# Attention's first key and query parts and its last normalisation, moved across the borders of its stage

## The diff under test

- The identity matrix and `raw` outlive their stages. The projection, behind the store of its last keys, loads the raw rows of the first pair.
- For the first pair ACT makes only the two high parts, and VectorE makes the low parts from the raw rows; POOL begins with its memsets. The twelve transfers go out head by head, with a semaphore per head, and TensorE waits for three of them before each head. The step rows, the second pair's raw rows and its parts are issued later.
- The last block's trip of the sums, its normalisation on POOL and the store of the last pair are done in the merge stage, between its first loads. Merge's first input is waited for by halves, its rows of `x` are loaded two chunks ahead in the loop, not one, and TensorE does not wait for merge's constants.

```diff
@@ -226,6 +226,10 @@
 
             chunks(sync, chunk)
             store_k(NCH - 1, 1, NCH // 2 - 1)
+            for s_stored in (*s_qs, *s_ks):
+                sync.wait_ge(s_stored, (NCH // 2) * 16)
+            for o, src in enumerate((kT_s, qT_s)):
+                sync.dma_start(raw[:, o:o + 1, :], src[0:P, 0:1, :]).then_inc(s_in, 16)
             for s_stored in (*s_qs, *s_ks, *s_vs):
                 sync.wait_ge(s_stored, (NCH // 2) * 16 + 16)
...
+class End:
+
+
+    def __init__(self, nc, ctx):
+        m = Space(nc, ctx, "end")
+        self.oT = m.sb("oT", [P, 2, S])
+        self.pv_out, self.sum_out = ([m.sb(f"{name}{o}", [P, CH]) for o in range(2)] for name in ("pv_out", "sum_out"))
+        self.some_sums, self.all_sums = m.sb("some_sums", [P, 2, 16]), m.sb("all_sums", [P, 16])
+        self.some_recips, self.recip = m.sb("some_recips", [P, 16]), m.sb("recip", [P, CH])
+        self.s_sums_out = m.sem("sums_evacuated")
+        self.s_sd, self.s_ss = m.sems("sums_stored", 2), m.sem("sums_spread")
+        self.s_added, self.s_rec = m.sem("sums_added"), m.sem("reciprocal")
+        self.s_rd, self.s_rb = m.sem("recips_stored"), m.sem("recips_in")
+        self.s_out = m.sem("oT_written")
+        self.s_o = m.sems("oT_stored", 2)
+
+
+def attend(nc, s_mark, s_pe0, s_top, end, ident, raw, s_in, qT_s, kT_s, v_s, qkv_max, o_inv, diag_in, tri_in, step_q, step_k, rows_s, sums_s, recip_s, oT_s):
 
...
         def _(sync):
-            for dst, src in ((ident, ident_in), (diag16, diag_in), (tri, tri_in)):
-                sync.dma_start(dst[:, :], src).then_inc(s_const, 16)
+            for dst, src in ((diag16, diag_in), (tri, tri_in)):
+                sync.dma_start(dst[:, :], src).then_inc(s_fill, 16)
 
             def load_raw(n):
                 b, g = n // G, n % G
-                if n > 0:
-                    wait_apart(sync, s_split, n * 4)
+                wait_apart(sync, s_split, n * 4)
+                if n == 1:
+                    wait_apart(sync, s_lo, 2)
                 for o, src in enumerate((kT_s, qT_s)):
                     sync.dma_start(raw[:, o:o + 1, :], src[b * P:(b + 1) * P, g:g + 1, :]).then_inc(s_in, 16)
 
@@ -784,19 +801,23 @@
                 wait_apart(sync, s_out, done)
                 sync.dma_start(oT_s[b * P:(b + 1) * P, g:g + 1, :], oT[:, n % 2:n % 2 + 1, :]).then_inc(s_o[n % 2], 16)
 
-            for n in range(2):
-                load_raw(n)
-                if n == 0:
-                    load_v(0)
-                    load_v(1)
-                    for buf in kq:
-                        sync.dma_start(buf[QK + 2:QK_ROWS, 1, :, :], step_q).then_inc(s_fill, 16)
-                        sync.dma_start(buf[QK:QK_ROWS, 0, :, :], step_k).then_inc(s_fill, 16)
-                load_parts(n)
-            load_raw(2)
+            load_v(0)
+            load_v(1)
+            wait_apart(sync, s_lo, 2)
+            for j in range(4):
+                for r, (k_part, q_part) in enumerate(((0, 2), (1, 2), (0, 3))):
+                    sync.dma_start(kq[0][r * HD:(r + 1) * HD, :, j, :],
+                                   hi_lo[j * HD:(j + 1) * HD, k_part:q_part + 1:q_part - k_part, :]).then_inc(s_head[j], 16)
+            sync.sem_inc(s_qk[0], 12 * 16)
+            load_raw(1)
+            for buf in kq:
+                sync.dma_start(buf[QK + 2:QK_ROWS, 1, :, :], step_q).then_inc(s_fill, 16)
+                sync.dma_start(buf[QK:QK_ROWS, 0, :, :], step_k).then_inc(s_fill, 16)
             load_max_rows(0, 32)
             wait_apart(sync, s_init, 5)
             sync.dma_start(sums_s[0], sum_out[0][0:P:HD, :]).then_inc(s_sd[0], 16)
+            load_parts(1)
+            load_raw(2)
 
             for blk in range(BLOCKS):
                 n = blk // 2
@@ -815,14 +836,11 @@
                 store_recips(blk)
                 load_recips(blk)
                 store_first_sums(blk)
-            spread_sums(BLOCKS)
-            store_recips(BLOCKS)
-            load_recips(BLOCKS)
-            store_oT(PAIRS - 1, BLOCKS + 3)
             sync.wait_ge(s_in, PAIRS * 32)
             for o in range(2):
-                sync.wait_ge(s_o[o], PAIRS * 8)
                 sync.wait_ge(s_v[o], PAIRS * 8)
+            sync.wait_ge(s_rb, BLOCKS * 16 + 16)
+            sync.wait_ge(s_o[0], PAIRS * 8)
...
@@ -843,8 +861,6 @@
                 pool.wait_ge(s_rb, blk * 16 + 16)
                 pool.tensor_tensor(oT[:, n % 2, half * CH:(half + 1) * CH], pv_out[half][:, :], recip[:, :], ALU.mult).then_inc(s_out, 1)
 
-            low_part(0, 0)
-            low_part(0, 1)
             pool.memset(probT[:, 1, :, :, :], 0.0).then_inc(s_init, 1)
             pool.memset(pair_sum[:, 2:4, :, :], 1.0).then_inc(s_init, 1)
             pool.memset(pv_out[0][:, :], 0.0).then_inc(s_init, 1)
@@ -866,7 +882,6 @@
                     if p == 1:
                         normalise(blk)
             normalise(BLOCKS)
-            normalise(BLOCKS + 1)
 
         @block.vector
         def _(dve):
@@ -918,6 +933,11 @@
                 dve.wait_ge(s_added, blk + 1)
                 dve.reciprocal(some_recips[:, :], all_sums[:, :]).then_inc(s_rec, 1)
 
+            dve.wait_ge(s_scale, 2)
+            for o in range(2):
+                dve.wait_ge(s_split, 2 * o + 2)
+                dve.scalar_tensor_tensor(hi_lo[:, 2 * o + 1, :], raw[:, o, :], sc[:, 8 + o:9 + o], hi_lo[:, 2 * o, :],
+                                         ALU.mult, ALU.subtract).then_inc(s_lo, 1)
             for head in range(4):
...
@@ -937,7 +957,6 @@
                             split_max_rows(place[blk, "maxima"], blk + 1)
                         if p == 3 and n == 1:
                             reciprocals(blk)
-            reciprocals(BLOCKS)
 
         @block.scalar
...
-            for n in range(2):
-                act.wait_ge(s_in, n * 32 + 32)
-                if n == 1:
-                    act.wait_ge(s_lo, 2)
-                    act.wait_ge(s_qk[0], 12 * 16)
-                for o in range(2):
-                    split(n, o, 0)
-                    split(n, o, 1)
+            act.wait_ge(s_in, 32)
+            for o in range(2):
+                act.activation(hi_lo[:, 2 * o, :], raw[:, o, :], ACT.Identity, scale=sc[:, 8 + o:9 + o]).then_inc(s_split, 2)
+            act.wait_ge(s_in, 2 * 32)
+            act.wait_ge(s_lo, 2)
+            for s_parts in s_head:
+                act.wait_ge(s_parts, 3 * 16)
+            for o in range(2):
+                split(1, o, 0)
+                split(1, o, 1)
             act.wait_ge(s_init, 5)
             for blk in range(BLOCKS):
                 for p in range(4):
...
             pe.sem_inc(s_pv, 1)
-            pe.wait_ge(s_const, 3 * 16)
             pe.wait_ge(s_scale, 1)
             spread_max(pe, "pe", qkv_max[:, :], 3, tops, acc, ident, ones, s_pe0, s_top, NCH + 3)
 
@@ -1057,15 +1077,15 @@
                                          start=(p % 2 == 0), stop=(p % 2 == 1))
                 last.then_inc(s_sum, 1)
 
-            pe.wait_ge(s_qk[0], 12 * 16)
             for head in range(4):
+                pe.wait_ge(s_head[head], 3 * 16)
                 for n in range(8):
                     make_scores(head * 8 + n, 0, head, n)
             turn_maxima(32, 0)
             for head in range(2):
                 for n in range(8):
...
@@ -1151,18 +1173,55 @@
                 sync.sem_inc(s_mark, 1)
                 sync.dma_start(xs[:, q * CT:(q + 1) * CT, :], x[bass.ds(n % NCH * CH, CH), :].rearrange("(t p) d -> p t d", p=P)).then_inc(s_x[q], 16)
 
-            load_oT(0, 0)
+            def last_sums_stored():
+                sync.wait_ge(end.s_sums_out, blocks * 2 + 1)
+                sync.dma_start(sums_s[1], end.sum_out[1][0:P:HD, :]).then_inc(end.s_sd[1], 16)
+
+            def last_sums_spread():
+                for o in range(2):
+                    sync.wait_ge(end.s_sd[o], blocks * 16 + 16)
+                sync.sem_inc(s_mark, 1)
+                sync.dma_start(end.some_sums[:, :, :], sums_s.rearrange("o j (a c) -> (j a) o c", c=16)).then_inc(end.s_ss, 16)
+
+            def last_recips_stored():
+                sync.wait_ge(end.s_rec, blocks + 1)
+                sync.sem_inc(s_mark, 1)
+                sync.dma_start(recip_s.rearrange("j (a c) -> (j a) c", c=16), end.some_recips[:, :]).then_inc(end.s_rd, 16)
+
+            def last_recips_in():
+                sync.wait_ge(end.s_out, blocks + 2)
+                sync.wait_ge(end.s_rd, blocks * 16 + 16)
+                sync.sem_inc(s_mark, 1)
+                sync.dma_start(end.recip[:, :], recip_s.unsqueeze(1).broadcast_to([4, HD, CH])).then_inc(end.s_rb, 16)
+
+            def last_oT_stored():
+                n = pairs - 1
+                sync.wait_ge(end.s_out, blocks + 3)
+                sync.sem_inc(s_mark, 1)
+                sync.dma_start(oT_s[n // G * P:(n // G + 1) * P, n % G:n % G + 1, :], end.oT[:, n % 2:n % 2 + 1, :]).then_inc(end.s_o[n % 2], 16)
+
+            for half in range(2):
```

(77 more changed lines are left out.)

## What the kernel has to compute

```python
q, k, v = layernorm(x) @ Wq + bq, ctx @ Wk + bk, ctx @ Wv + bv      # 16 heads of 32
logits = q @ k.T / sqrt(32) + log(tril * 1e-9 + 1e-9)                # per head, 1024 x 1024
x = x + softmax(logits) @ v @ Wo + bo
h = quantize16(gelu(quantize16(layernorm(x)) @ quantize8(W_in) + b_in))
out = x + h @ quantize8(W_out) + b_out
```

## The kernel as it stood

| what | us |
|---|---|
| measured, median of 3 (lowest to highest) | 3581.16 (3581.12 to 3582.08) |
| profiled execution, its own time | 3580.61 |
| its span | 3578.8 |
| PE busy | 3402.0 (95%) |
| VectorE's last operation of the projection begins | 587.81 |
| first instruction of the attention stage | 590.42 |
| first instruction of the merge stage | 2398.15 |

### Profiler output for the unedited kernel

How to read it: one execution, slowest core, us unless ns; L and a number is a source line. 1 busy time by engine, 2 the same in 40 slices (tenths; PEclk the granted TensorE clock), 3 DMA queues, 4 the chain that set the end, 5 groups by cost and what they waited for, 6 DMA issues and landing times. The chain is left out here.

```text
span 3578.8 us, 54827 instructions
## 1 busy us (share of the span) xinstructions
PE 3402.0 (95%) x19242; PEld 1384.1 (39%) x19242; DVE 2510.4 (70%) x4050; ACT 2150.2 (60%) x2525; POOL 1656.2 (46%) x810
## 2 busy tenths in 40 slices
PE   6999996999999999999999999969869999799999
PEld 3444442233333333333333333324434444344444
DVE  7777774777777777777777777718754444467775
ACT  3444442577777777777777777646645555566664
POOL 0000001587887887887887887766641111100000
PEclk8999997899999999999999999989989999899999
DMA  5444544232332322322323323127854544566553
GB/s 198 162 173 165 178 149 118 67 88 67 89 83 71 91 77 76 91 71 82 91 66 87 89 64 92 47 91 281 291 193 195 199 188 176 234 245 241 233 211 117
DMA packets 218326, 494.60 MB, mean 138 GB/s; under 512 B 46306, under 2 KB 80226, under 8 KB 191338
## 3 DMA queue, kind: packets, MB, share of 16 engines
q1 hardware_dynamic: 205088, 441.92, 37.4%
q10 hardware_dynamic: 13056, 50.33, 3.5%
HBM read 255.18 MB, written 186.67 MB: 123 GB/s over the span
## 5 line engine op out<-in xcount | busy, mean ns | idle before, releaser
L896 DVE TENSOR_REDUCE p_half_max<-p_scores 128x1 f32<-128x512 f32 x2048 | 1287.1, 685 | 376.1 <-PE p_scores L1017 361.3
L862 POOL TENSOR_TENSOR p_pair_sum<-p_probT 128x1024 f32<-128x1024 f32 x512 | 1205.5, 2363 | 348.0 <-ACT p_probT L983 347.7
L983 ACT ACTIVATE p_probT<-p_scoresT 128x1024 f32<-128x1024 f32 x1024 | 1008.1, 1024 | 321.8 <-PE p_scoresT L1039 215.8
L1017 PE MATMUL p_scores<-p_kq 96*128 96x512 f16 x2048 | 700.2, 387 | 22.2 <-DMA p_kq<-p_hi_lo 22.0
L1036 PE MATMUL p_scoresT<-p_kq 106*128 106x512 f16 x2048 | 640.9, 379 | 5.4 <-ACT p_probT L983 5.3
L1045 PE MATMUL p_acc<-p_probT,p_v 128*32 128x512 f32 x4112 | 506.7, 599 | 0.0
L1017 PEld LDWEIGHTS p_scores<-p_kq 96*128 96x128 f16 x2048 | 190.4, 97 | 595.9 <-DVE p_half_max L896 342.4
L1453 PE MATMUL p_acc<-p_hi,all_win 128*128 128x512 f16 x1024 | 389.8, 381 | 12.6 <-POOL p_lo L1358 12.6
L1453 PE MATMUL p_acc<-p_lo,all_win 128*128 128x512 f16 x1024 | 389.6, 380 | 0.0
L1404 DVE TENSOR_REDUCE p_high<-p_g 128x1 f32<-128x2048 f32 x64 | 146.3, 2286 | 247.0 <-ACT p_g L1435 247.0
L1435 ACT ACTIVATE p_g<-p_acc,p_b_in,p_alpha 128x512 f32<-128x512 f32 x256 | 194.0, 778 | 173.9 <-PE p_acc L1453 173.8
(11 more groups left out here) (187 smaller groups left out, 4302.4 us busy)
## 6 DMA issues: line engine op xcount, KB each, us to landing
h_s<-p_g SPq DMA_DIRECT2D x64, 1024.0 KB, 3.9
p_h<-h_s SPq DMA_DIRECT2D x64, 1024.0 KB, 8.2
p_kq<-p_hi_lo SPq DMA_DIRECT2D x384, 128.0 KB, 2.4
p_x<-x SPq DMA_DIRECT2D x33, 1024.0 KB, 8.9
p_oT<-oT_s SPq DMA_DIRECT2D x36, 512.0 KB, 4.6
p_raw<-xnT_s SPq DMA_DIRECT2D x17, 1024.0 KB, 6.6
p_recip<-recip_s SPq DMA_DIRECT2D x65, 256.0 KB
p_ctx<-ctxT SPq DMA_DIRECT2D x16, 1024.0 KB, 6.9
```

The costliest lines, as they stand in the source:

```text
L862: pool.tensor_tensor(pair_sum[:, p, j:j + 2, :], probT[:, p % 2, j:j + 2, 0, :], probT[:, p % 2, j:j + 2, 1, :], ALU.add).then_inc(s_pre, 2)
L896: dve.tensor_reduce(half_max[:, par, j * 4 + n // 2, n % 2:n % 2 + 1], scores[:, u % 3, :], axis=AX.X, op=ALU.max, negate=True).then_inc(s ...
L983: act.activation(probT[:, p % 2, j, :, :], scoresT[:, j % 2, :, :], ACT.Exp).then_inc(s_exp, 1)
L1017: pe.matmul(scores[:, u % 3, :], kq[par][0:QK, 1, j, (blk % 2 * 4 + qt) * P:(blk % 2 * 4 + qt + 1) * P], kq[par][0:QK, 0, j, half * CH:(ha ...
```

## A guess before measuring

The prediction placed the gain in TensorE's idle time at attention's two ends, its steady loop unchanged: 11.5 us at the start plus 13 at the end, 24.5 us in sum, giving 3556.5 us, range 3550 to 3563 us.

## Timing with the edit

New time over old: 0.995, so faster.

| | before | after |
|---|---|---|
| median of 6 runs each, us | 3581.14 (3579.16 to 3582.08) | 3562.99 (3560.90 to 3565.28) |
| ratio to before, 95% interval | | 0.995 (0.9937 to 0.9963) |
| profiled execution, its own time | 3580.61 | 3565.28 |
| span | 3578.8 | 3563.3 |
| PE busy | 3402.0 (95%) | 3407.3 (96%) |

The kernel is 18.2 us faster where 24.6 were forecast, and its median lies at the very top of the forecast range. The profiled execution of the changed kernel is the slowest of its six, so the traces differ by 15.5 us only.

What follows compares the result with a forecast made beforehand.

Steps and rivals of the forecast that it cites:

- an earlier scale: Start of attention: the identity lies ready, so PE's small product no longer waits for the constants; about 3.0 us off.
- raw rows already there: Start of attention: raw rows load under the projection's last stores, so ACT's first split comes near 594.6 us, against 598.10.
- quicker splits: Start of attention: two high parts on ACT and two low parts on DVE end near 598.5 us, against 604.6.
- three transfers in place of twelve: Start of attention: PE needs only three transfers, 2.0 us issue plus about 4.5 to land; starts near 605, against 617.28.
- 12 us, less up to 2: Start of attention: total gain 12 us, less up to 2 if POOL's memsets slow DVE's low parts; summed as 11.5.
- attention's blocks as untouched: Attention's steady loop: nothing inside it is changed; the change acts only where TensorE idles before and after it.
- its way to a slower kernel: Both loops: reordered SyncE queue holds loads behind moved waits, adding lag each round, to about 3595 us; chance of slower 0.02.
- 14.5 us: End of attention: merge can begin near 2384 and PE near 2394.5 us, against 2398.15 and 2408.93; gain 14.5 us.
- the 1.5 us given back in the merge: Merge: last POOL multiplication (1.26 us) delays second chunk's low parts; SyncE some 8 us later, third chunk's loads perhaps late.

## Looking back

### Why the forecast was right in direction and too large

**The main cause.** The kernel became 18.2 us faster (15.5 between the two traces), because TensorE stands still less at both ends of attention: at the start it reaches its first score tile 11.5 us sooner after the projection, and at the end it reaches the merge's first product 17.1 us sooner after attention's last operation on ACT. It gives back 9.6 us inside the merge and 3.0 us in attention's first block. The forecast was 24.6 us and allowed 1.5 us for what comes back; measured were 12.6.

**The start came out right partly by luck.** The forecast summed an earlier scale, raw rows already there, quicker splits, and three transfers in place of twelve before the first tile: 12 us, less up to 2. Measured were 11.5, but two errors cancel in it. Counted from the end of the projection, ACT's first split came 3.4 us later than forecast. Of these, 2.6 us are the memsets, to which the forecast had given up to 2 us for slowing VectorE's low parts. The low parts were not slowed; they took 1.24 us each. What was held was the 3 by 3 multiplication before the scales: it took 2.82 us and ended at 596.25 us, when the memset that had begun at 592.72 and took 3.52 ended too. With the memsets behind the low parts it took 0.22 us and the first tile came 2.6 us sooner. The other 0.9 us: attention's first instruction came 3.5 us after VectorE's last one of the projection, 2.6 in the kernel before; why was not tried. On the other side, the first three transfers brought TensorE to its first tile 3.9 us after they began to be issued, where the forecast had 6.5, since it took their time to land from the last of twelve.

**A wait in the first block was missing.** The forecast took attention's blocks as untouched. But the second pair's parts and the third pair's raw rows had moved behind the first block's maxima: SyncE issued these raw rows 32.9 us after the first score tile, 16.6 in the kernel before. ACT, which takes its work in order, waited 3.00 us for them with exponentials behind it. With only these rows issued earlier, the wait went and the first block shortened from 46.19 to 43.29 us, against 43.21 in the kernel before. The forecast had named such a reordering only in its way to a slower kernel, as a lag in each round; it came once.

**The merge begins even sooner than forecast.** The forecast had 14.5 us; 17.1 were measured, since merge began 0.3 us after ACT's last operation, where 1.6 had been allowed, and since the halves of the first input are split as they land: ACT's first split there came 3.8 us after the stage began, 5.1 in the kernel before. No run separates the two.

**The step that failed is the 1.5 us given back in the merge.** It was 9.6. The forecast counted the last multiplication at its own 1.26 us, as if its operands would be there, and let SyncE enter its loop some 8 us later against TensorE at next to no cost; it was 15.3 us later. The trip of the sums took 11.7 us from ACT's last evacuation to POOL's multiplication when nothing else moved, and 21.8 us among the merge's first loads, which ran at about 380 GB/s while its first hops were under way. So POOL stood 5.43 us, TensorE 7.21 us before the second chunk, and SyncE, which waited for the multiplication in order to store the last pair, issued the third chunk's rows 16.4 us after the merge's first product (1.0 before).

**Two waits lay one behind the other.** Moving the multiplication behind the second chunk's low parts cut TensorE's wait there from 7.21 to 2.01 us and won nothing: the third chunk's loads were issued later still, TensorE then stood 8.87 us behind ACT, which waited for them, and the kernel took 3565.7 us. With those loads also issued ahead of SyncE's wait, the merge took 239.0 us from its first product, not 246.3, and the kernel 3556.5 us. With the trip left out altogether it took 239.8 us. Of the 9.6 us lost, some 7 were thus these two waits and the slow clock behind them. That taking away the first alone wins nothing was shown; the second alone was not tried.

**Why the trip was slow.** Its hops queued behind larger loads: with the spread issued ahead of the rows of x it took 1.8 us, not 5.7. Nothing was won by that, because the other hops stayed slow (19.7 us for the whole trip) and the second chunk's loads, now issued behind it, came late: TensorE stood 7.82 us, and the kernel took 3562.6 us. The Trainium skill's page "DMA: Bandwidth & Descriptors", section "Queues, rings and completion order", says that each transfer engine consumes the descriptors of a ring in order; the trace agrees, as SyncE's spread of 16 KB landed late behind its own megabyte.

**What is left, and what stays open.** Some 2.4 us of the merge's loss remain with both waits removed. In that kernel TensorE's waits before the second and the third chunk were 3.26 us together, 1.2 more than in the kernel before. The rest fits the clock: the merge's first products ran at a granted clock of 0.50, which is 1.2 GHz, for 5.3 us, where the kernel before left that level after 2.7 us, and at half the speed 2.6 us more of it would cost 1.3 us (an estimate); the work of its first two chunks was 1.4 us longer. By the same estimate the changed kernel, which spent 5.5 us at that level in its first chunk and 4.7 in its second, lost 3.8 us to the clock, and its trace has 3.7 us of longer work. What sets how long the level lasts was not tried.

### What to carry to other kernels

A latency chain moved under other work is hidden only if no engine takes it in order ahead of work that is needed soon: look for each queue that waits for it, the compute engine's and the one that issues transfers, because removing the first wait alone may win nothing. Price its hops under the traffic that they will meet: the three small ones here took 4 to 6 us each in place of 1.5 to 2. And when transfers are reordered at a start, check for each one moved back who waits for it in order, and with what behind it.

### What the runs showed of the hardware

- A 3.5 us memset on GpSimd held a VectorE operation of 3 by 3 elements between SBUF tiles until it ended (2.82 us against 0.22). VectorE's operations on 128 by 1 elements passed beside the next memset of 3.53 us in 0.15 to 0.21 us each. The low parts, which read two SBUF tensors, took 1.24 us each, beside memsets of 0.52 us as without them. The Trainium skill's page "SBUF — State Buffer", section "SBUF: two separate sides", says that the two engines share a pair of ports as an exclusive lock, taken by VectorE in a two-port mode, or with two SBUF inputs only against a GpSimd operation that reads SBUF. By that rule a memset, which reads nothing, lets the low parts pass. The trace does not speak against it, but only the first 0.7 us of the low parts ran beside a memset; for the 3 by 3 operation the rule fits if it runs in such a mode, which no row shows.
- In the seven kernels with the moved border TensorE paused 9.8 to 10.2 us before the merge, and its first products then ran at a granted clock of 0.50 for 2.7 to 5.7 us; after the pause of 27.21 us in the kernel before it was 2.7 us. So the length of the pause does not set how long the low level lasts. In the changed kernel the pause of 7.21 us brought it back: the second chunk ran at 0.85 on the whole, and its matmuls took 14.57 us of busy time in place of 12.28.
